# Bilinear spreads of a graph network by 128x128 weight blocks in place of row gathers

## What was changed

A grid of 49x49 cells (destination window by source window) with 128 places each is laid out ahead of the layers, with one spare cell per destination window for edges over 128. `survey_edges` packs each edge into two words and finds where every destination window starts; `fill_grid` ranks the edges of one destination window within their cells and moves them to their places by 36 one-hot matmuls; `unpack_grid` splits the words and writes four 128x2450 tables (place of source, place of destination, weight, relation) to DRAM. For the first spread `spread_weights` makes, for each source window and cell, a weighted one-hot of the destinations (GpSimd) and a one-hot of the sources (VectorE), multiplies them into a 128x128 weight block, counts relations by another matmul, copies the block to SBUF (ScalarE), stores it to DRAM, and multiplies it with the nodes of its destination window. The second spread (`spread_again`) loads the blocks back and multiplies. If edges are out of order or a cell overflows, a second copy of the program with the gathers runs in place of the first; one branch around all layers replaces the small ones. The records in order of source are loaded after the mean layer.

```diff
+RUN = 36
+SPAN = RUN * P
+CELLS = REAL_WIN + 1
+CODE_D, CODE_R = P, P * P
+NAT = 3
+WORDS = 2
+SPARE = REAL_WIN
...
+def survey_edges(nc, k, grid, src, dst, etype, ew):
...
+            c.step(nc.vector.scalar_tensor_tensor(node[:], code[:], float(CODE_D), node[:], ALU.mult, ALU.add))
+            c.step(nc.vector.tensor_copy(tmp[:], raw["rel"][:]))
+            c.step(nc.vector.scalar_tensor_tensor(node[:], tmp[:], float(CODE_R), node[:], ALU.mult, ALU.add))
+            c.did(nc.vector.tensor_scalar(nat[:, :, 1], node[:], 1.0, None, ALU.add))
+            c.step(nc.vector.tensor_copy(nat[:, :, 2], weight[:]))
+            v.sem_inc(packed, 1)
...
+def fill_grid(nc, k, grid):
...
+            for i in range(REAL_WIN):
+                if i % 7 == 0:
+                    sp.reg_load(regs, grid.first[0:1, i:i + 7])
+                first = sp.snap(regs[i % 7], min_val=0, max_val=EDGES - SPAN)
+                if i >= 2:
+                    sp.wait_ge(loaded, i - 1)
+                    sp.wait_ge(ranked, i - 1)
+                sp.dma_start(edge[:, i % 2].rearrange("p c w -> p (c w)"),
+                             grid.natural[bass.ds(first, SPAN), :].rearrange("(p c) w -> p (c w)", p=P)
+                             ).then_inc(came[i % 2], 16)
...
+                pool.wait_ge(ranked, i + 1)
+                if i >= 2:
+                    pool.wait_ge(moved, i - 1)
+                for q in range(WORDS):
+                    last = nc.gpsimd.tensor_tensor(cargo[:, b, :, q, :], at_cell[:, b],
+                                                   edge[:, b, :, 1 + q:2 + q].broadcast_to([P, RUN, CELLS]), ALU.mult)
+                last.then_inc(loaded, 1)
...
+                pe.wait_ge(loaded, i + 1)
+                for c in range(RUN):
+                    last = nc.tensor.matmul(ps_grid[:, b, 0:WORDS * CELLS], at_rank[:, b, c, :],
+                                            cargo[:, b, c].rearrange("p w s -> p (w s)"),
+                                            start=c == 0, stop=c == RUN - 1)
+                last.then_inc(moved, 1)
...
+            def count(i):
+                b = i % 2
+                v.wait_ge(came[b], 16 * (i // 2 + 1))
+                c.step(nc.vector.tensor_scalar(key[:, b], edge[:, b, :, 0], -float(P * i), None, ALU.add))
+                c.step(nc.vector.tensor_tensor(mine[:, b], key[:, b].unsqueeze(1).broadcast_to([P, REAL_WIN, RUN]),
+                                               k.count[:, 0:REAL_WIN].unsqueeze(2).broadcast_to([P, REAL_WIN, RUN]),
+                                               ALU.is_equal))
+                hits = mine[:, b].rearrange("p s c -> p (s c)")
+                c.step(nc.vector.tensor_tensor_scan(cum[:, b, 1:1 + REAL_WIN * RUN], hits, hits, 0.0,
+                                                    ALU.add, ALU.max))
+                ends = cum[:, b].rearrange("p (s c) -> p s c", c=RUN)[:, :, 0]
+                c.step(nc.vector.tensor_sub(total[:, b], ends[:, 1:CELLS], ends[:, 0:REAL_WIN]))
+                v.sem_inc(counted, 1)
+            count(0)
+            for i in range(REAL_WIN):
+                b = i % 2
+                if i + 1 < REAL_WIN:
+                    count(i + 1)
+                v.wait_ge(based, i + 1)
+                ends = cum[:, b].rearrange("p (s c) -> p s c", c=RUN)[:, :, 0]
+                c.step(nc.vector.tensor_sub(base[:], ps_base[:, b, 0:REAL_WIN], ends[:, 0:REAL_WIN]))
+                c.step(nc.vector.tensor_tensor(place[:], cum[:, b, 1:1 + REAL_WIN * RUN].rearrange(
+                    "p (s c) -> p s c", c=RUN), base[:].unsqueeze(2).broadcast_to([P, REAL_WIN, RUN]), ALU.add))
+                c.step(nc.vector.tensor_mul(place[:], place[:], mine[:, b]))
+                c.step(nc.vector.tensor_reduce(rank[:], place[:].rearrange("p s c -> p c s"), AX, ALU.add))
+                c.step(nc.vector.tensor_scalar(over[:], rank[:], float(P), None, ALU.is_gt))
+                c.step(nc.vector.scalar_tensor_tensor(rank[:], over[:], -float(P), rank[:], ALU.mult, ALU.add))
+                c.step(nc.vector.scalar_tensor_tensor(cell[:], key[:, b], -float(SPARE), over[:], ALU.add, ALU.mult))
+                c.step(nc.vector.tensor_sub(cell[:], key[:, b], cell[:]))
+                if i >= 2:
+                    v.wait_ge(moved, i - 1)
+                c.did(nc.vector.tensor_tensor(at_rank[:, b], rank[:].unsqueeze(2).broadcast_to([P, RUN, P]),
+                                              k.count1[:].unsqueeze(1).broadcast_to([P, RUN, P]), ALU.is_equal))
+                c.step(nc.vector.tensor_tensor(at_cell[:, b], cell[:].unsqueeze(2).broadcast_to([P, RUN, CELLS]),
+                                               k.count[:, 0:CELLS].unsqueeze(1).broadcast_to([P, RUN, CELLS]),
+                                               ALU.is_equal))
+                v.sem_inc(ranked, 1)
...
+def each_window(eng, body):
+    body(0, 0)
+    with eng.Fori(0, (REAL_WIN - 1) // 2) as i:
+        body(i * 2 + 1, 1)
+        body(i * 2 + 2, 0)
+def spread_weights(nc, k, grid, name, nodes, out, per_rel):
...
+                    sp.wait_ge(held, w * TGS + (j + 1))
+                    sp.sem_inc(stick, 1)
+                    sp.dma_start(grid.blocks[:, bass.ds(w, 1), bass.ts(j, TG * P)].rearrange("p a b -> p (a b)"),
+                                 block_w[:, j % HELD].rearrange("p t d -> p (t d)")).then_inc(wrote[j % HELD], 16)
...
+                for j in range(TGS):
+                    if since(w, 1) or j >= 2:
+                        pool.wait_ge(joined, w * TGS + (j - 1))
+                        pool.sem_inc(ptick, 1)
+                    for t in range(TG):
+                        q = j * TG + t
+                        last = nc.gpsimd.tensor_scalar(hot_d[:, j % 2, t, :], k.count[:], now[:, h, 0, q:q + 1],
+                                                       now[:, h, 1, q:q + 1], ALU.is_equal, ALU.mult)
+                    last.then_inc(weighed, 1)
...
+                    nc.vector.tensor_tensor(hot_r[:, j % 2], at(3, RELS),
+                                            k.count[:, 0:RELS].unsqueeze(1).broadcast_to([P, TG, RELS]), ALU.is_equal)
+                    nc.vector.tensor_tensor(hot_s[:, j % 2], at(0, P), k.count[:].unsqueeze(1).broadcast_to([P, TG, P]),
+                                            ALU.is_equal).then_inc(marked, 1)
...
+                    act.wait_ge(joined, w * TGS + (j + 1))
+                    act.sem_inc(atick, 1)
+                    if since(w, 1) or j >= HELD:
+                        act.wait_ge(wrote[j % HELD], (w * (TGS // HELD) + j // HELD) * 16)
+                        act.sem_inc(atick, 1)
+                        act.wait_ge(spent, w * TGS + (j - HELD + 1))
+                        act.sem_inc(atick, 1)
+                    nc.scalar.copy(block_w[:, j % HELD].rearrange("p t d -> p (t d)"),
+                                   ps_w[:, j % 2].rearrange("p a b -> p (a b)")[:, 0:TG * P]).then_inc(held, 1)
...
+            def join(w, j):
+                pe.wait_ge(marked, w * TGS + (j + 1))
+                pe.sem_inc(etick, 1)
+                pe.wait_ge(weighed, w * TGS + (j + 1))
+                pe.sem_inc(etick, 1)
+                if since(w, 1) or j >= 2:
+                    pe.wait_ge(held, w * TGS + (j - 1))
+                    pe.sem_inc(etick, 1)
+                bank = ps_w[:, j % 2].rearrange("p a b -> p (a b)")
+                for t in range(TG):
+                    nc.tensor.matmul(bank[:, bass.ts(t, P)], hot_d[:, j % 2, t, :], hot_s[:, j % 2, t, :],
+                                     start=True, stop=True)
+            def count(h, j):
+                for t in range(TG):
+                    last = nc.tensor.matmul(ps_rel[:, h, 0:RELS], hot_s[:, j % 2, t, :], hot_r[:, j % 2, t, :],
+                                            start=j == 0 and t == 0, stop=j == TGS - 1 and t == TG - 1)
+                last.then_inc(joined, 1)
+            def spread(w, h, j):
+                pe.wait_ge(held, w * TGS + (j + 1))
+                pe.sem_inc(etick, 1)
+                for t in range(TG):
+                    d = j * TG + t
+                    x = nodes[:, d, :] if d < REAL_WIN else nodes[:, bass.ds(w, 1), :].rearrange("p a f -> p (a f)")
+                    last = nc.tensor.matmul(ps_out[:, h, 0:FEAT], block_w[:, j % HELD, t, :], x,
+                                            start=d == 0, stop=d == CELLS - 1)
+                last.then_inc(spent, 1)
+            def body(w, h):
+                for j in range(TGS):
+                    join(w, j)
+                    if j == 0 and since(w, 1):
+                        pe.wait_ge(taken, w)
+                        pe.sem_inc(etick, 1)
+                    count(h, j)
+                    if j:
+                        spread(w, h, j - 1)
+                    elif since(w, 1):
+                        spread(w - 1, 1 - h, TGS - 1)
+            each_window(pe, body)
...
+def spread_again(nc, k, grid, name, nodes, out):
```

(235 more changed lines are left out.)

458 lines of the change are left out of this document (330 added, 128 removed).

## What the kernel has to compute

```python
def _spmm(edge_val, edge_row, edge_col, x, n):
    gathered = edge_val[:, None] * x[edge_col]
    return jax.ops.segment_sum(gathered, edge_row, num_segments=n)
Lf = _spmm(edge_val, edge_row, edge_col, features, n)
inter_feature = Lf * features
inter_part1 = (Lf + features) @ W1 + b1
Li = _spmm(edge_val, edge_row, edge_col, inter_feature, n)
inter_part2 = Li @ W2 + b2
return inter_part1 + inter_part2
```

## The kernel as it stood

| | |
|---|---|
| time, median of 3 | 18087.93 us (18083.71 to 18128.47) |
| span of the profiled execution | 18112.8 us |
| busy: TensorE, its weight loads | 10014.8 us (55%), 7226.8 us (40%) |
| busy: VectorE, ScalarE, GpSimd | 9923.6 (55%), 1418.9 (8%), 12541.0 us (69%) |
| granted TensorE clock, 10200 to 11000 and 11000 to 12000 us (spreads) | 0.53, 0.52 |
| DMA over the span | 1290.78 MB, 71 GB/s |
| 528 KB loads of the attention stream, issue to landing | 3.5 us |
| GpSimd, 128x1836 f32 memset; 128x128 f32 affine select | 1627 ns; 294 ns |
| ScalarE, 128x512 copy from PSUM | 586 ns |

### Profiler output for the unedited kernel

One profiled execution on the slowest core, in us unless ns is written; L12 is line 12 of the kernel. 1 busy time (PEld: TensorE's weight loads), 2 busy tenths in 40 slices (PEclk: granted clock), 3 DMA queues, 4 the chain that ended last, 5 costly groups with the idle time before them and its releaser, 6 DMA issues. The chain is left out here.

```text
span 18112.8 us, 235947 instructions
## 1 busy us (share of the span) xinstructions
PE 10014.8 (55%) x53012; PEld 7226.8 (40%) x53013; DVE 9923.6 (55%) x25599; ACT 1418.9 (8%) x2786; POOL 12541.0 (69%) x13073
## 2 busy tenths in 40 slices
PE   0199998771899997632333333333344444555554
PEld 0044444661344446622333323333344444355554
DVE  5877777882677778844333333333455555444444
ACT  0010011220101102210000000000000000111110
POOL 0377777776677777775777767777477777277776
PEclk9999999996555558975665555555666666655555
DMA  0233333330333333311111131111433332222123
GB/s 24 32 108 110 108 108 101 107 107 23 98 110 108 108 102 107 106 49 52 52 51 52 51 50 52 52 52 52 48 70 70 70 70 70 75 50 50 50 50 47
DMA packets 1013494, 1290.78 MB, mean 71 GB/s; under 512 B 529464, under 2 KB 732428, under 8 KB 1013270
## 3 DMA queue, kind: packets, MB, share of 16 engines
q0 software_dynamic: 391808, 692.60, 17.2%
q1 hardware_dynamic: 577814, 595.84, 11.0%
q10 hardware_dynamic: 43776, 1.26, 0.1%
HBM read 993.61 MB, written 289.76 MB: 71 GB/s over the span
## 5 line engine op out<-in xcount | busy, mean ns | idle before, releaser
L1083 POOL DMA_INDIRECT spread_rows<-nodes,spread_slot_index x3456 | 3380.9, 978 | 1259.3 <-issue 1051.1
L818 POOL DMA_INDIRECT maxima_rows<-gat_rows,maxima_slot_index x3456 | 3262.4, 944 | 1297.3 <-issue 963.2
L1165 PE MATMUL spread_ps_sum<-spread_msg,spread_hot 128*128 128x136 f32 (+1 forms) x6912 | 1654.2, 433 | 3249.1 <-DVE spread_msg L1294 1769.1
L1165 PEld LDWEIGHTS spread_ps_sum<-spread_msg,spread_hot 128*128 128x128 f32 x6912 | 1538.6, 330 | 3364.6 <-issue 3364.6
L1083 POOL DMA_INDIRECT mean_rows<-nodes,mean_slot_index x1728 | 1913.8, 1108 | 702.0 <-issue 526.2
L890 DVE TENSOR_REDUCE maxima_tile_best<-maxima_ps_z 128x4 f32<-128x512 f32 x3456 | 2352.8, 681 | 10.3 <-PE maxima_ps_z L871 9.6
L1083 POOL DMA_INDIRECT relate_rows<-nodes,relate_slot_index x1728 | 1766.3, 1022 | 848.0 <-issue 525.6
L584 POOL DMA_INDIRECT rec_s<-attend_scatter_out,attend_scatter_where x1616 | 1814.2, 1123 | 711.2 <-issue 390.0
L868 PE MATMUL maxima_ps_z<-top_ident,maxima_hide 128*128 128x512 bf16 x3456 | 2085.0, 603 | 182.9 <-issue 154.6
L871 PE MATMUL maxima_ps_z<-maxima_scores,top_pick 12*128 12x128 bf16 x13824 | 2081.6, 302 | 0.0
L1199 DVE TENSOR_TENSOR spread_hot<-top_count,top_sorted_s 128x1024 f32<-128x1024 f32 x432 | 529.3, 1226 | 2756.5 <-DMA spread_rows<-nodes,spread_slot_index 2753.3
(11 more groups left out here) (251 smaller groups left out, 12092.8 us busy)
## 6 DMA issues: line engine op xcount, KB each, us to landing
gat_edges<-maxima_rows SPq DMA_DIRECT2D x432, 528.0 KB, 2.8
attend_rows<-gat_edges SPq DMA_DIRECT2D x432, 528.0 KB, 3.5
maxima_rows<-gat_rows,maxima_slot_index POOLq DMA_INDIRECT x3456
spread_rows<-nodes,spread_slot_index POOLq DMA_INDIRECT x3456
mean_attrs<-in_edge_attr SPq DMA_DIRECT2D x864, 64.0 KB
mean_rows<-nodes,mean_slot_index POOLq DMA_INDIRECT x1728
relate_rows<-nodes,relate_slot_index POOLq DMA_INDIRECT x1728
rec_s<-attend_scatter_out,attend_scatter_where POOLq DMA_INDIRECT x1616
```

The source lines that it names most:

```text
L818: nc.gpsimd.indirect_dma_start(rows[:, s, t, :], None, k.gat_rows, At(slot_index[:, s, t:t + 1], 0)).then_inc(gathered[s], 16)
L1083: nc.gpsimd.indirect_dma_start(rows[:, s, t, :], None, table, At(slot_index[:, s, t:t + 1], 0)).then_inc(gathered[s], 16)
L1165: last = nc.tensor.matmul(sums(b, t // 2), hot[:, s, t, :], msg[:, b, t, :], start=t % 2 == 0, stop=t % 2 == 1)
```

## Timing with the edit

The kernel now needs 0.82% more time.

The changed kernel takes 18,247.65 us (18,228.39 to 18,253.76) against 18,085.82 us (18,079.30 to 18,128.47): a ratio of 1.0082, 95% interval 1.0068 to 1.0096. It is 0.8% slower.

What follows compares the result with a forecast made beforehand. The prediction took GpSimd's row gathers to bound the two spreads: 4.51 ms and some 0.05 ms of table stores go, new serial pieces add 4.3 ms, 0.3 ms won. It predicted 17,800 us, range 17,250 to 18,700.

Steps and rivals of the forecast that it cites:

- What is removed: Both spreads of the bilinear layer: GpSimd's row gathers, 4.51 ms, all go; attention, mean and relations stay.
- GpSimd's one-hot: First spread: GpSimd at about 0.3 us an operation, one per cell, stays below TensorE's roughly 1.85 ms.
- The spread's other term: First spread, TensorE: six f32 instructions per cell at an estimated 125 ns, 2450 cells, about 1.85 ms.
- The preparation: Ahead of the layers: grid fill about 31 us times 49 windows, 1.5 ms; survey and unpacking add 0.15 ms.
- The clock: TensorE in the spreads: dense 128x128 f32 work runs more like attention, at clock 0.94, than at 0.50.
- The stated way to be wrong: Clock stays near 0.5: spread 1 takes 3.3 ms, spread 2 1.1, ending at 19,600 us; slower overall given 0.33.
- The second spread: Spread 2: two instructions per cell and 160 MB read back, about 0.8 ms.

## Afterwards

### Why the prediction was wrong

The forecast was 17,800 us, 0.3 ms won; the kernel became 0.16 ms slower. The main cause of the outcome is that GpSimd could not deliver the weighted one-hots of the first spread: 912 ns each, 2450 of them, 2200 of the stage's 2290 us. That left 1.68 ms won in the bilinear layer, less than the 1.80 ms that the preparation of the grid costs ahead of everything. With two of every five one-hots moved to VectorE, and nothing else changed, the first spread took 1649 us and the kernel 17,585 us, 2.9% less than before. With the one-hots left on GpSimd but made without the edge weight, 597 instead of 792 ns each, it took 17,621 us.

- **What is removed: right.** The gathers of both spreads, 4510 us, are gone, and the stretch of the bilinear layer went from 4733.7 to 3052.6 us.
- **GpSimd's one-hot: the step that failed.** The forecast took 0.3 us an operation, from an affine select of the same 128x128 shape (294 ns), and let GpSimd stay below TensorE. The operation compares against one scalar of its lane and multiplies by another, and takes 792 ns where VectorE runs nothing beside it; without the multiplication 597 ns. A row of another operation of the same shape was no price for it. Priced at 0.79 us, five per group make 3.96 us, above the 3.36 us that TensorE needs (1644.60 us over 490 groups, with two of five one-hots made by VectorE).
- **Contention: not in the sum.** One of the five in nearly every group took over 1 us, up to 1.48, instead of 0.79 us, beside VectorE's 640-wide comparison. Over 490 groups the mean of 912 against the median of 792 ns is worth an estimated 0.29 ms (2450 x 0.12 us); the operation's own price above TensorE's pace, 0.60 us a group, is worth 0.30 ms. The two together, 0.59 ms, are near the 0.64 ms that moving two one-hots away gave back. The split is worked out, not measured by a run of its own.
- **The spread's other term was too high.** TensorE was put at 1.85 ms with 125 ns an f32 instruction; with two of five one-hots made by VectorE it was fed in time and took 1.645 ms, 112 ns each, and the kernel ended below the forecast.
- **The preparation: right in the loop, short outside it.** The fill was forecast at 31 us a window and took 30.4 us, a chain through VectorE (21.7), GpSimd's cargo (6.4) and a load (1.9), 1.51 ms in all. Survey and unpacking were put at 0.15 ms and took 0.29 ms, of which VectorE stood 94.5 us at the end of the survey while its records were stored. With the grid made but left unused the kernel took 19,916 us, the kernel before plus this preparation.
- **The clock: right in the main.** The stated way to be wrong was a clock near 0.5 in the spreads. They ran at 0.92 and 1.00, of which 1.00 is the 2.4 GHz level. The 0.92 is a mean: the clock stood at the 1.2 GHz level for 352 of the 2290 us, in a stage in which TensorE kept waiting for GpSimd. With two of five one-hots made by VectorE those waits were gone, and after the stage's first 32 us the clock stayed at 1.00. The forecast named a rival that did not come, and none for the engine that feeds TensorE.
- **The second spread was overpriced.** Forecast 0.8 ms, measured 0.55 ms: TensorE was busy 550.54 of 552 us while 290 GB/s came from DRAM, so the read-back did not hold it. This term and TensorE's in the first spread, both priced too high, hid part of the miss on GpSimd.

The sum, then: 1.80 + 2.29 + 0.55 = 4.64 ms against the 4.51 ms of gathers, where the forecast had 1.65 + 1.85 + 0.8 = 4.3 ms.

### What to carry to other kernels

Replacing gathers by dense one-hot matmuls moves the question to the engine that builds the one-hots: price that engine per operation in exactly the form used (how many scalars, one-hot by one-hot or several at once), and compare its group time with TensorE's group time, here 4.56 against 3.36 us. Work that is shifted between VectorE and GpSimd to run side by side is worth its overlap only if the two do not shut each other out: here an extra buffer that let them overlap won 2.3 of 8.4 us a window, while two of five one-hots, moved to VectorE outright, won 0.66 ms. And a preparation that serves two uses is a full term of the sum, 1.80 of 4.64 ms.

### What the runs showed of the hardware

- **VectorE and GpSimd take turns in some pairs of operations.** Beside a GpSimd multiply of 3.22 us with two inputs, a 36-element operation of VectorE took 3.25 instead of 0.18 us, and a two-input one of 1764 elements 4.97 instead of 2.00 us: the wait was the rest of GpSimd's instruction, not a share of the rate. In the spread it went the other way: GpSimd's 0.79 us became 1.48 beside VectorE's 0.82 us. The Trainium skill, "SBUF — State Buffer", section "Who interferes with whom", says so: the two share one pair of ports as an exclusive lock held for an instruction, and a two-input operation of VectorE contends with a GpSimd one that reads SBUF. For the two-input operations the trace agrees, with these numbers. The 36-element operation has one tensor input, and such a one contends by that section only in the modes that use both ports; no run shows in which mode it ran. VectorE's own 128x128 one-hot, with one tensor input too, took at most 397 ns beside GpSimd's.
- **This narrow one-hot costs GpSimd 2.3 times VectorE's time.** The same 128x128 one-hot with its weight took 792 ns on GpSimd and 347 ns on VectorE (medians). The Trainium skill, "GPSIMD Engine Reference", section "4.1 Engine selection", sends elementwise work to VectorE but calls one-input operations roughly line rate on GpSimd; at 792 against 347 ns that was not seen here for 128 elements, and the measurement decides.
- **Waiting cost TensorE more than the waits.** The same instructions of the first spread were busy 1894.74 us at a mean clock of 0.92 with waits between them and 1644.60 us at 0.99 without. With the waits the clock alternated between its two levels, at 213 ns (1.2 GHz) and 117 ns (2.4 GHz) an instruction in two neighbouring stretches; without them it stayed at 2.4 GHz and an instruction took 112 ns.
